# A fused convolution and state-space kernel on one core: TensorE runs the chunk states ahead of the image projection, and the next exponents ahead of the carried products

## The chip, the cores and the metric

The kernel runs on one core of one Trainium2 chip. The metric is the device time of one execution in microseconds (us), as a median over runs. Lower is better.

## What is computed

The input is eight images of 128 channels and 128 x 128 pixels. Two layers follow each other.

Layer 0 stacks four shifted copies of the image and the image itself, runs three depthwise convolutions over the 640 channels (a scale, a 3x3 with dilation 8, a 3x3 with dilation 12), adds them, maps the 640 channels to 128 and adds the input again.

Layer 1 is a gated block. Its trunk, cut to what matters here:

```
o  = silu(depthwise3x3(lin1(x)))               # 128 channels
s  = o as a sequence of tokens @ fc_in         # 32 features for each token
y1 = mamba2(s);  y2 = flip(mamba2(flip(s)))    # forward and backward
o  = (y1 + y2) @ fc_out, normalised over the batch
x  = sigmoid(conv4(o)) * x + x
```

with, for each direction of `mamba2`,

```
z, x, B, C, dt = split(s @ W_in);  x, B, C = silu(causal_conv1d(x, B, C))
h[t] = exp(dt*A) * h[t-1] + dt*x[t] (outer) B[t]      # a 64 x 64 state
y[t] = h[t] . C[t] + D * x[t]
y    = rmsnorm(y * silu(z)) @ W_out
```

## The kernel before, in words

The program has three stages. The first computes the convolutions of layer 0 channel by channel and spills them. The last applies the batch normalisation and the gate. The change is in the middle stage, and so is all that the prediction speaks of.

The middle stage works on tiles of 512 tokens (four image rows), 32 tiles for each image. It is a software pipeline. In batch round `b` the front half `t` works on image `b`, and the back half `g` on image `b - 1`, both in the same step; `z` is `g` of one step earlier (`g.on(1)`), for work that runs one step late. So there are eight rounds with a front half (the first has no back half), and a ninth, called the tail, with a back half only. In the tail the projections of the seven earlier images, `past(g, k0, k1)`, fill TensorE. Between rounds every engine runs a serial preparation, `pre` or `after`.

Each engine has its own `step(t, g)`, which writes its work in a fixed order. `run` (line 406) calls it for the steps of a round: six written out, twenty in a loop of two steps per turn, and the rest written out. The engines meet only in counting semaphores: `pe.wait_ge(t1_done, ...)` holds the next instruction of TensorE, and with it all that TensorE has behind it.

TensorE's step before: `exponents(g)` (L1395 to L1397), `inputs(g)` (the products for B and C, L1360, six matmuls into bank `pb[0]` and six into `pb[1]`; then the token products, L1364 and L1369), `pointwise(t, 0)` (L1313, L1314), `pairs(g)` (transposes L1376, scores L1385), `pointwise(t, 1)` (L1316 to L1321), `lin(t)`, the image projection (L1329), `chunk_states(g)` (L1408), `turned(z)` (transposes L1454), `products(g)` (L1420), `fc(t)` (L1338), and last `carried(g)` (L1430), the product of C with the states carried in from earlier chunks.

VectorE's step: `carried_part(z)` (L1128, the tile `t1`, reads what `carried` wrote), five taps of the depthwise convolution (L1033), `norm(z)` (L1140, L1142), `scaled_x` (L1096), one tap, `scaled_b` (L1100), `mixes` (L1106), a tap and the sum of taps (L1038), `take_conv` (L1010), `states(g)` (L1116, eight operations in a chain, one for each chunk), `rest_of_s(t)` (L1044, reads what `fc` wrote and waits for ScalarE's first copy of it), `sums(g)` (L1122, two operations, the tile `t2`).

ScalarE's step: exponentials (L834), silu of B and C (L819, L821), `squares(z)` (L839), silu of the tokens (L826, L829), `smooth` (L806), `take_lin` (L780), `take_y` (L844), `late(t)` (L813, the copy of what `fc` wrote), borders, and the first two taps (L798). GpSimd makes the gated output (L698, L701), its norm (L706, L708) and the steps for the exponents (L692).

The chain of waits round a step is this: `chunk_states` releases `states`, `states` releases `carried`, `carried` releases `t1`, and `t1` releases the next step's `inputs`, since the bank `pb[1]` and a part of `pb[2]` that `inputs` overwrites hold what `t1` reads. The bank `pb[0]` is free as soon as `t2` is done.

Of the kernel before, what the change touches and what calls it, by code (L numbers as in the profile page):

```python
# [107 lines left out]
def program(nc, a):  # L108
    with ExitStack() as ctx:
# [5 lines left out]
        def sem(name):  # L115
            s = ctx.enter_context(nc.semaphore(name))
            sems.append(s)
            return s
# [252 lines left out]
        t1_done = sem("t1_done")  # L371
# [525 lines left out]
        def _(dve):  # L897
# [220 lines left out]
            def sums(g):  # L1118
                dve.wait_ge(yi_done, g.count())
                dve.wait_ge(yz_done, g.back(1).count())  # L1120
                for d in range(2):
                    dve.scalar_tensor_tensor(t2[:, :, d, :], xs[:, :, d, :], dskip[:, d:d + 1],  # L1122
                                             pb[0][:].rearrange("p (m d q) -> p m d q", m=M, d=2)[:, :, d, :], ALU.mult, ALU.add).then_inc(t2_done, 1)
# [7 lines left out]
            def past(g, k0, k1):  # L1131

                for k in range(k0, min(k1, B - 1)):
                    i = g.v * (2 * (B - 1)) + (g.c * (B - 1) + k)
                    dve.wait_ge(o3_done, i + 1)
                    dve.bn_stats(stats[:, bass.ds(i, 1), :].rearrange("p a s -> p (a s)"), past_bank[k % 3][:]).then_inc(st3_done, 1)
# [7 lines left out]
            def step(t, g):  # L1144
                z = g and g.on(1)
                g = g and g.on(0)
                tail = g and not t
                if z:
                    carried_part(z)
                if t:  # L1150
                    block_conv(t, 2, 7)
                if tail:
                    past(g, 0, 1)
                if z:
                    norm(z)
                if g:
                    scaled_x(g)
                if t:
                    block_conv(t, 7, 8)
                if g:  # L1160
                    scaled_b(g)
                if tail:
                    past(g, 1, 2)
                if g:
                    mixes(g)
                if t:
                    block_conv(t, 8, 10)
                    take_conv(t)
                if tail:
                    past(g, 2, 4)  # L1170
                if g:
                    states(g)
                if t:
                    borders(t)
                if tail:
                    past(g, 4, 6)
                if t:
                    rest_of_s(t)
                if g:
                    sums(g)  # L1180
                if tail:
                    past(g, 6, B - 1)

            run(dve, step, pre)


# [37 lines left out]
        def _(pe):  # L1224
# [98 lines left out]
            def lin(t):  # L1323
                u = t.on(2)
                if u:
                    pe.wait_ge(x1_done, u.count())
                    pe.wait_ge(sl_done, t.at(5).count())
                    pe.wait_ge(o1_done, t.at(3).count())
                    mm(misc_bank[:], lin1[:], x1[u.slot][:], start=True, stop=True).then_inc(lin_done, 1)  # L1329
# [13 lines left out]
            def dir_rows(d):  # L1343
                return slice(d * DS, (d + 1) * DS)
# [7 lines left out]
            def inputs(g):  # L1352
                pe.wait_ge(s4_loaded[g.slot], g.dma(4))
                pe.wait_ge(t2_done, g.back(1).count(2))
                pe.wait_ge(t1_done, g.back(1).count())
                passes = ((0, 0), (0, 1), (1, 0))
                for k in range(2):
                    for n, (hw, hs_) in enumerate(passes):
                        for d in range(2):
                            ins = mm(pb[k][dir_rows(d), :], wbc_h[:, hw, d, k * DS:(k + 1) * DS], s4[g.slot][d][:, hs_, :], start=n == 0, stop=n == 2)  # L1360
                ins.then_inc(bc_done, 1)
                pe.wait_ge(h_done, g.back(1).count(K))
                for m in range(0, M, 2):
                    mm(xz[:, m:m + 2, :, 0, :], ones_h[:], cbx_h[:].unsqueeze(1).to_broadcast([DS, 2, 2, DI]), start=True, stop=False, skip_group_check=True)  # L1364
                for m in range(M):
                    for d in range(2):
                        o = (2 * (m % 2) + d) * P
                        for n, (hw, hs_) in enumerate(passes):
                            ins = mm(pb[2 + m // 2][:, o:o + P], s4[g.slot][d][:, hs_, m * P:(m + 1) * P], wtok_h[:, hw, d, :],  # L1369
                                     start=False, stop=m % 2 + d == 2 and n == 2, skip_group_check=True)  # L1370
                ins.then_inc(tok_done, 1)
# [17 lines left out]
            def exponents(g):  # L1389
                pe.wait_ge(m_done, g.back(1).count())  # L1390
                pe.wait_ge(ynT_done, g.back(2).count())
                for d, mask in enumerate((gt_h, lt_h)):
                    out = ex_bank[:, d * M * CH:(d + 1) * M * CH]
                    pe.wait_ge(am_done, g.count(2, d + 1))
                    mm(out, ident_h[:], neg[d][:].rearrange("p m t -> p (m t)"), start=d == 0, stop=False, skip_group_check=True)  # L1395
                    mm(out, mask[:], am[d][:, 0].rearrange("p m t -> p (m t)"), start=False, stop=False, skip_group_check=True)
                    mm(out, mask[:], am[d][:, 1].rearrange("p m t -> p (m t)"), start=False, stop=d == 1, skip_group_check=True).then_inc(d_done, 1)  # L1397
# [59 lines left out]
            def step(t, g):  # L1457
                z = g and g.on(1)
                g = g and g.on(0)
                tail = g and not t  # L1460
                if g:
                    exponents(g)
                    inputs(g)
                if t:
                    pointwise(t, 0)
                if tail:
                    past(g, 0, 2)
                if g:
                    pairs(g)
                if t:  # L1470
                    pointwise(t, 1)
                    lin(t)
                if tail:
                    past(g, 2, 4)
                if g:
                    chunk_states(g)
                if tail:
                    past(g, 4, 5)
                if z:
                    turned(z, g or z)  # L1480
                if tail:
                    past(g, 5, 6)
                if g:
                    products(g)
                if t:
                    fc(t)
                if tail:
                    past(g, 6, B - 1)
                if g:
                    carried(g)  # L1490

            def after(b):
                last = Tile(b, b * NT, 0, -1)
# [115 lines left out]
```

## Time and profile before

| | |
|---|---|
| median of 3 runs | 6770.54 us (6763.34 to 6772.06) |
| the profiled execution's own time | 6756.68 us |
| span of its trace | 6754.9 us |
| TensorE matmul busy | 5743.2 us, 85% of the span |
| VectorE busy | 4610.0 us, 68% |
| ScalarE busy | 3576.7 us, 53% |
| GpSimd busy | 2390.1 us, 35% |
| mean granted TensorE clock | 0.939 of full speed |

The shares are means over three stages with different limits, so they don't tell what bounds the middle stage. For that the trace has to be read in a single step of the pipeline.

### The profile page before, as it was taken

The page shows a single profiled execution, that of the slowest core. Times are in us where ns is not written, and L with a number is a line of the kernel's source. Part 1 is how long each engine was busy: PE and PEld are TensorE (multiplying, and loading weights), DVE is VectorE, ACT ScalarE, POOL GpSimd, SP SyncE. Part 2 cuts the span into 40 slices and gives each one's busy share as a digit, 9 for nine tenths or more (in the row PEclk, how much of TensorE's full clock was granted, in tenths as well). Part 3 has the DMA queues.
Part 4 walks back from the last instruction along what each step waited for, and adds up shares of the span by engine and source line. Part 5 has one row for each costly group of instructions (what it writes and reads, how often), then busy time and mean ns, then how long its engine had stood idle before and what let it go on. Part 6 is the DMA issues. An engine that isn't in the chain of part 4 may idle for free.

```text
span 6754.9 us, 242918 instructions
## 1 busy us (share of the span) xinstructions
PE 5743.2 (85%) x89252; PEld 3197.6 (47%) x89252; DVE 4610.0 (68%) x8970; ACT 3576.7 (53%) x5626; POOL 2390.1 (35%) x3353
## 2 busy tenths in 40 slices
PE   8999999967599879969969978996996996998666
PEld 3444444433255445535535545554553554555222
DVE  4555555535588868868868877886886887666433
ACT  4555555523366556646646655664664664443455
POOL 0000000000066545636636545654563663554000
PEclk9999999988799999989989989998998998999888
DMA  7999999967566556646646645664664664555999
GB/s 282 333 335 333 336 333 335 334 224 171 121 175 174 154 140 176 175 119 177 176 117 177 174 137 156 173 170 121 177 177 117 177 175 141 172 171 157 372 427 413
DMA packets 851837, 1435.81 MB, mean 213 GB/s; under 512 B 106384, under 2 KB 550640, under 8 KB 792944
## 3 DMA queue, kind: packets, MB, share of 16 engines
q1 hardware_dynamic: 851440, 1430.90, 66.1%
q8 instruction: 203, 3.33, 0.2%
q14 instruction: 194, 1.59, 0.1%
HBM read 865.37 MB, written 565.19 MB: 212 GB/s over the span
## 4 chain that ended last, share of the span: by engine, by line
PE 49%; DVE 12%; DMA 8%; issue 6%; ACT 2%; SPq 1%; POOL 1%; DVEq 0%; ACTq 0%; POOLq 0%
PE bank L1360 6%; PE bank L1369 5%; DVE arena L1116 4%; PE bank L1316 4%; DMA result<-arena 4%; PE bank L1313 3%; PE bank L1320 3%; PE bank L1314 3%; PE bank L1329 3%; PE bank L1318 3%; DMA arena<-in_x 2%; PE bank L1408 2%; PE bank L1385 2%; PE bank L1420 2%; DMA arena<-y_spill 2%
## 5 line engine op out<-in xcount | busy, mean ns | idle before, releaser
L1262 PE MATMUL bank<-arena 32*128 32x512 f16 x15360 | 880.4, 375 | 19.6 <-DVE arena L966 10.6
L1033 DVE SCALAR_TENSOR_TENSOR bank<-arena,dww,bank 128x512 f32<-128x512 f32 x1024 | 763.0, 745 | 35.1 <-ACT bank L798 35.1
L1033 DVE SCALAR_TENSOR_TENSOR arena<-arena,dww 128x512 f32<-128x512 f32 x768 | 773.3, 1007 | 0.0
L806 ACT ACTIVATE arena<-arena,dwb 128x512 f32<-128x512 f32 x256 | 184.8, 722 | 1103.7 <-DVE arena L1038 1103.7
L974 DVE TENSOR_SCALAR arena<-bank 128x512 f32<-128x512 f32 x512 | 329.7, 686 | 643.1 <-PE bank L1262 643.1
L698 POOL TENSOR_TENSOR arena<-arena 128x512 f32<-128x512 f32 x256 | 325.4, 1271 | 1090.7 <-DVE arena L1128 1090.7
L1116 DVE SCALAR_TENSOR_TENSOR arena<-arena,bank 128x64 f32<-128x64 f32 x2048 | 574.5, 281 | 188.5 <-PE bank L1408 123.7
L706 POOL TENSOR_TENSOR rs<-ssq,minus_half 128x8 f32<-128x8 f32 x256 | 518.9, 2027 | 471.7 <-DVE ssq L1142 471.7
L1262 PEld LDWEIGHTS bank<-arena 32*128 32x128 f16 x15360 | 370.9, 91 | 516.7 <-issue 108.2
L758 ACT ACTIVATE arena<-bank 128x512 f32<-128x512 f32 x512 | 276.5, 591 | 526.1 <-PE bank L1262 526.1
L658 POOL MEMSET arena<- 128x780 f32 x2 | 1.5, 749 | 1403.8 <-SPq L511 1403.8
L1275 PE MATMUL bank<-arena 32*32 32x512 f16 x15360 | 468.5, 375 | 0.0
L1360 PE MATMUL bank<-arena,wbc_h 128*64 128x512 f16 x3072 | 390.8, 389 | 77.9 <-DVE arena L1128 74.3
L1533 PE MATMUL bank<-arena,wfin 128*128 128x512 f32 x512 | 314.4, 772 | 153.0 <-DMA arena<-y_spill 148.3
L701 POOL TENSOR_TENSOR arena<-arena 128x512 f32<-128x512 f32 x256 | 392.4, 1533 | 20.1
L1369 PE MATMUL bank<-wtok_h,arena 128*128 128x128 f16 x6144 | 388.0, 220 | 0.0
L1219 DVE SCALAR_TENSOR_TENSOR arena<-arena 128x512 f32<-128x512 f32 x256 | 172.5, 691 | 296.0 <-ACT arena L893 170.4
L1313 PE MATMUL bank<-arena,w 128*128 128x512 f32 x512 | 294.5, 658 | 89.3 <-DMA arena<-in_x 88.3
L1369 PEld LDWEIGHTS bank<-wtok_h,arena 128*128 128x128 f16 x6144 | 344.1, 98 | 55.1 <-issue 55.1
L1338 PE MATMUL bank<-arena,fcdt 128*48 128x256 f32 x1024 | 179.8, 431 | 212.7 <-ACT arena L806 198.6
L834 ACT ACT_TABLE_LOAD x248 | 318.2, 1283 | 64.2 <-PE bank L1397 48.0
L819 ACT ACT_TABLE_LOAD x256 | 328.4, 1283 | 4.7
(226 smaller groups left out, 12376.7 us busy)
## 6 DMA issues: line engine op xcount, KB each, us to landing
stack_spill<-arena SPq DMA_DIRECT2D x256, 1024.0 KB, 4.0
arena<-stack_spill SPq DMA_DIRECT2D x257, 512.0 KB
arena<-s_spill SPq DMA_DIRECT2D x1024, 128.0 KB, 3.4
arena<-stack_spill SPq DMA_DIRECT2D x514, 192.0 KB
arena<-y_spill SPq DMA_DIRECT2D x72, 1024.0 KB, 9.7
arena<-center_spill SPq DMA_DIRECT2D x257, 256.0 KB
arena<-in_x SPq DMA_DIRECT2D x257, 256.0 KB
arena<-in_x_planes SPq DMA_DIRECT2D x128, 512.0 KB, 5.2
```

What stands on the lines that cost most here:

```text
L698: pool.tensor_tensor(ysum[:], t1[:], t2[:], ALU.add).then_inc(ysum_done, 1)
L701: pool.tensor_tensor(yz[:], ysum[:], zs[:], ALU.mult).then_inc(yz_done, 1)
L706: pool.tensor_tensor(rs[:], ssq[:], half[:], ALU.pow).then_inc(rs_done, 1)
L819: act.activation(Bs[:], pb[0][:], ACT.Silu, bias=cbB[:, 0:1], scale=1.0 / WSCALE).then_inc(bs_done, 1)
L974: dve.tensor_scalar(ya[ch.slot][:, hb * HB:(hb + 1) * HB, r, :], bank[r][:].rearrange("p (b w) -> p b w", w=W), 1.0 / WSCALE, None, ALU.mu ...
L1033: dve.scalar_tensor_tensor(rows(acc_odd) if j == 7 else sum_j, block_source(u, j), dww[:, j:j + 1], sum_j, ALU.mult, ALU.add).then_inc(dw_ ...
L1116: dve.scalar_tensor_tensor(dst, own[:, k, :], pd[g.slot][:, k:k + 1], pb[2 + k % 2][:, o:o + DI], ALU.mult, ALU.add).then_inc(h_done, 1)
L1262: ins = mm(bank[r][:], tw[g, j * TG:j * TG + 4 * MB], xx[g, bs, XB + COFF[j]:XB + COFF[j] + W], start=n == 0, stop=n == len(work) - 1)
L1275: ins = mm(bank[4 + hb][q * MB:(q + 1) * MB, :], tw[g, j * TG + 4 * MB:(j + 1) * TG], xx[g, hb * HB:(hb + 1) * HB, XB + COFF[j]:XB + COFF[ ...
L1313: mm(out, w4[:, 4, :], y[:, 4], start=True, stop=False)
L1360: ins = mm(pb[k][dir_rows(d), :], wbc_h[:, hw, d, k * DS:(k + 1) * DS], s4[g.slot][d][:, hs_, :], start=n == 0, stop=n == 2)
L1369: ins = mm(pb[2 + m // 2][:, o:o + P], s4[g.slot][d][:, hs_, m * P:(m + 1) * P], wtok_h[:, hw, d, :], start=False, stop=m % 2 + d == 2 and ...
```

## The change

The matmuls and vector operations stay the same. Four places in the order change: in TensorE's step `chunk_states(g)` stands ahead of `lin(t)`; `carried(g)` leaves the end of the step and stands as `carried(z)` in the next one, behind `exponents` and ahead of `inputs`; the wait for `t1_done` in `inputs` moves from ahead of all twelve products to ahead of the last six; and in VectorE's step `sums(g)` stands ahead of `rest_of_s(t)`.

```diff
@@ VectorE, step
                 if tail:
                     past(g, 4, 6)
+                if g:
+                    sums(g)
                 if t:
                     rest_of_s(t)
-                if g:
-                    sums(g)
@@ TensorE, inputs
             def inputs(g):
                 pe.wait_ge(s4_loaded[g.slot], g.dma(4))
                 pe.wait_ge(t2_done, g.back(1).count(2))
-                pe.wait_ge(t1_done, g.back(1).count())
                 passes = ((0, 0), (0, 1), (1, 0))
                 for k in range(2):
+                    if k == 1:
+                        pe.wait_ge(t1_done, g.back(1).count())
                     for n, (hw, hs_) in enumerate(passes):
@@ TensorE, step
                 if g:
                     exponents(g)
+                if z:
+                    carried(z)
+                if g:
                     inputs(g)
@@
                     pointwise(t, 1)
-                    lin(t)
                 if tail:
                     past(g, 2, 4)
                 if g:
                     chunk_states(g)
+                if t:
+                    lin(t)
@@
                 if tail:
                     past(g, 6, B - 1)
-                if g:
-                    carried(g)
```

On TensorE, in a step of the middle stage, the instructions from the end of `pointwise` to the next `inputs` stood like this before (64x64 rows are one tile's part of a matmul group, REGISTER_ALU rows compute a semaphore's target):

```order
L1321 MATMUL bank<-arena,w 128x4
L1329 MATMUL bank<-arena,lin 128x512
L1408 MATMUL bank<-arena 64x64 x16
L1454 MATMUL bank<-ident,arena 128x128 x4
L1420 MATMUL bank<-arena 64x64 x16
L1425 REGISTER_ALU
L1430 MATMUL bank<-arena 64x64 x16
L1394 REGISTER_ALU
L1395 MATMUL bank<-neg_f,ident_h 128x256
```

In the changed program the same place, with the waits, begins with the chunk states (now L1409):

```order
L1321 MATMUL bank<-arena,w 128x4
L1409 MATMUL bank<-arena 64x64 [waits bw_done,xdt_done,xs_done,z_done]
L1409 MATMUL bank<-arena 64x64 x15
L1329 MATMUL bank<-arena,lin 128x512 [waits o1_done,sl_done,x1_done]
L1455 MATMUL bank<-ident,arena 128x128 [waits m_done,yn_done]
L1455 MATMUL bank<-ident,arena 128x128 x3
L1421 MATMUL bank<-arena 64x64 [waits bw_done,m_done]
L1421 MATMUL bank<-arena 64x64 x15
```

The projection L1329 has moved behind the chunk states, and the carried products no longer end the step. They stand behind the exponents (L1396 to L1398), and the products of B and C (L1361) now fall into two halves with a wait each:

```order
L1396 MATMUL bank<-neg_b,ident_h 128x256 [waits am_done]
L1397 MATMUL bank<-arena,mask_lt_h 128x256
L1398 MATMUL bank<-arena,mask_lt_h 128x256
L1426 REGISTER_ALU
L1431 MATMUL bank<-arena 64x64 [waits h_done]
L1431 MATMUL bank<-arena 64x64 x15
L1361 MATMUL bank<-arena,wbc_h 64x512 [waits t2_done,s4_loaded1]
L1361 MATMUL bank<-arena,wbc_h 64x512 x5
L1361 MATMUL bank<-arena,wbc_h 64x512 [waits t1_done]
L1361 MATMUL bank<-arena,wbc_h 64x512 x5
```

The first six products now ask for `t2` and the loaded input only, and the last six for `t1`.

On VectorE, behind the last of the eight state operations (L1116), the two sums and the rest of `s` change places; before:

```order
L1116 SCALAR_TENSOR_TENSOR arena<-arena,bank 128x64
L1043 ISA
L1044 TENSOR_TENSOR arena<-bank,arena 112x256
L1122 SCALAR_TENSOR_TENSOR arena<-arena,dskip,bank 128x4x64 x2
L1128 TENSOR_TENSOR arena<-bank,arena 128x512
```

and in the changed program:

```order
L1116 SCALAR_TENSOR_TENSOR arena<-arena,bank 128x64
L1122 SCALAR_TENSOR_TENSOR arena<-arena,dskip,bank 128x4x64 x2
L1043 ISA
L1044 TENSOR_TENSOR arena<-bank,arena 112x256
L1128 TENSOR_TENSOR arena<-bank,arena 128x512
```

L1122, which makes `t2`, no longer stands behind L1044, which needs what `fc` wrote.

## Rows read from the trace of the kernel before

**Rows 1.** The page: busy time by engine, and the granted clock in 40 slices

```profile
PE 5743.2 (85%) x89252; PEld 3197.6 (47%) x89252; DVE 4610.0 (68%) x8970; ACT 3576.7 (53%) x5626; POOL 2390.1 (35%) x3353
PEclk9999999988799999989989989998998998999888
```

**Rows 2.** First starts of the norm (L1140): one round, and the tail

```profile
L1140 DVE TENSOR_REDUCE ssq<-arena x32: 672/686/689, 1855.9 to 2335.3; 128x8 f32<-128x512 f32 x32
...
L1140 DVE TENSOR_REDUCE ssq<-arena x32: 667/669/686, 5754.8 to 6225.4; 128x8 f32<-128x512 f32 x32
```

**Rows 3.** Waits of the whole span: us in total, times, longest

```profile
DVE ssq L1140 <- ACT arena L839: 208.8, 211, 3.8
...
PE bank L1430 <- DVE arena L1116: 156.1, 224, 1.9
...
DVE arena L1116 <- PE bank L1408: 123.7, 217, 1.0
...
PE bank L1360 <- DVE arena L1128: 74.3, 158, 0.8
...
PE bank L1395 <- issue: 31.5, 72, 0.8
```

**Rows 4.** Timeline, TensorE, one step: start us, us, instructions [idle before]

```profile
2051.43 0.28 PE L1395 MATMUL bank<-neg_f,ident_h 128*128 128x256 bf16 x1 [0.43 <-issue]
...
2052.18 1.49 PE L1360 MATMUL bank<-arena,wbc_h 128*64 128x512 f16 x12
...
2061.23 1.10 PE L1329 MATMUL bank<-arena,lin 128*128 128x512 f32 x2
...
2062.26 0.69 PE L1408 MATMUL bank<-arena 64*64 64x64 f32 x32
...
2064.55 0.64 PE L1338 MATMUL bank<-arena,fcdt 128*48 128x256 f32 x4
...
2065.81 0.69 PE L1430 MATMUL bank<-arena 64*64 64x64 f32 x32 [0.61 <-DVE arena L1116]
...
2067.72 1.49 PE L1360 MATMUL bank<-arena,wbc_h 128*64 128x512 f16 x12 [0.46 <-DVE arena L1128]
```

**Rows 5.** Timeline, VectorE and ScalarE, the same step

```profile
2049.73 0.38 ACT L813 ACTIVATE arena<-bank 112x256 f16<-112x256 f32 x1 [0.95 <-PE bank L1338]
...
2055.11 0.69 ACT L819 ACTIVATE arena<-bank,cbB 128x512 f32<-128x512 f32 x1
...
2056.93 0.69 DVE L1140 TENSOR_REDUCE ssq<-arena 128x8 f32<-128x512 f32 x1 [0.58 <-ACT arena L839]
...
2061.87 0.74 DVE L1010 SCALAR_TENSOR_TENSOR arena<-bank,cbias,arena 128x512 f32<-128x512 f32 x1
...
2063.16 2.50 DVE L1116 SCALAR_TENSOR_TENSOR arena<-arena,bank 128x64 f32<-128x64 f32 x8 [0.55 <-PE bank L1408]
...
2065.35 0.38 ACT L813 ACTIVATE arena<-bank 112x256 f16<-112x256 f32 x1 [1.04 <-PE bank L1338]
...
2065.77 0.42 DVE L1044 TENSOR_TENSOR arena<-bank,arena 112x256 f16<-112x256 f32 x1
...
2066.11 0.86 DVE L1122 SCALAR_TENSOR_TENSOR arena<-arena,dskip,bank 128x256 f32<-128x256 f32 x2
...
2066.89 0.68 DVE L1128 TENSOR_TENSOR arena<-bank,arena 128x512 f32<-128x512 f32 x1
```

**Rows 6.** Timeline, GpSimd beside two taps of VectorE

```profile
2052.18 1.27 POOL L698 TENSOR_TENSOR arena<-arena 128x512 f32<-128x512 f32 x1 [4.35 <-DVE arena L1128]
...
2052.53 1.47 DVE L1033 SCALAR_TENSOR_TENSOR arena<-arena,dww 128x512 f32<-128x512 f32 x1
...
2058.63 0.75 DVE L1033 SCALAR_TENSOR_TENSOR arena<-arena,dww 128x512 f32<-128x512 f32 x1
```

**Rows 7.** Timeline, TensorE, one step of the tail

```profile
6055.27 1.49 PE L1360 MATMUL bank<-arena,wbc_h 128*64 128x512 f16 x12 [0.84 <-DVE arena L1128]
...
6068.32 0.69 PE L1430 MATMUL bank<-arena 64*64 64x64 f32 x32
```

## The prediction, made before the changed kernel ran

> **What bounds the kernel now.** The page comes first [rows 1]. TensorE's matmuls are busy for 85% of the span and VectorE for 68%, both means over three stages, so neither is yet a bound of the middle stage. The granted clock is near full nearly everywhere, so TensorE's speed isn't in question here.
>
> Then the length of a step. The norm L1140 runs once in each step, 32 times in a round. Its first and last starts give (2335.3 - 1855.9) / 31 = 15.46 us for a step in a round that has both halves, and (6225.4 - 5754.8) / 31 = 15.18 us in the tail [rows 2]. The step shown in detail takes 2067.72 - 2052.18 = 15.54 us from one set of B and C products to the next [rows 4]. Seven rounds of 31 intervals and one tail of 31 are what the change can touch.
>
> Next, who waits for whom inside the step [rows 3, 4]. TensorE, which works almost without a break, stands still at two places. It waits 0.61 us for the last state (L1116) before the carried products, and 0.46 us for `t1` (L1128) before the products of B and C. Over the span these are 156.1 us in 224 waits and 74.3 us in 158. VectorE stands still at two places too: 0.55 us before the states, for the chunk states of TensorE, and 0.58 us before the norm, for ScalarE's squares [rows 5]. So no engine is the bound. A chain that runs to and fro is: chunk states (2062.26), states (2063.16), carried products (2065.81), `t1` (2066.89), products of B and C (2067.72). That is 5.46 us, and TensorE is idle for 0.61 + 0.46 = 1.07 us of them.
>
> **What the change does to each part.** No instruction is added or removed, apart from a wait. I work out how soon a step can follow the last in the new order. The anchor is the start of `fc` (L1338), called F, since TensorE runs without a stop from the B and C products to it.
>
> *TensorE's own path.* From the start of the twelve products to F it takes 2064.55 - 2052.18 = 12.37 us [rows 4]. That sum doesn't change when `lin` and the chunk states swap. The second six begin after half of 1.49, 0.74 us later, so from the second six to F it is 11.63 us. From F on: `fc` 0.64, the exponents 0.75 (2051.43 to 2052.18), then the carried products. These have the shape of the chunk states, and VectorE began 2063.16 - 2062.26 = 0.90 us after those had begun, so I take 0.90 from the carried products' start to `t1`. From `t1` to the products that wait for it is 2067.72 - 2066.89 = 0.83 us [rows 4, 5]. Sum 0.64 + 0.75 + 0.90 + 0.83 = 3.12, and with 11.63 a step of **14.75 us**. In 72 of the 8 x 32 = 256 steps TensorE also stood 31.5 us "for issue" before the exponents [rows 3], one such stop being the 0.43 us in [rows 4]; that place now lies on the path, which adds 31.5 / 256 = 0.12: **14.87 us**. With no wait for `t1` at all it would be 11.63 + 0.74 + 0.64 + 0.75 + 0.69 (the carried products' duration) = 14.45, or 14.57 with the stops. That is the floor.
>
> The Trainium skill, page "Advanced Engine Details and Errata", section "Control Flow Timing", gives about 108 ns for a compare-and-branch, and the stop lies where the loop turns. By it the stops would add some 0.05 us a step in place of 0.12 (an estimate from that page, one turn in two steps). The stop in the row is four times as long where it occurs, and the measurement decides; for the total it is a matter of some 15 us at most.
>
> *The path through ScalarE and VectorE.* From F to ScalarE's copy L813 it is 2065.35 - 2064.55 = 0.80. From that copy to the norm it is 2056.93 - 2049.73 = 7.20 (borders, two taps, exponentials, silus, squares; the norm waited for exactly this) [rows 5]. From the norm on VectorE is busy: its last operation ahead of the states (L1010) ends at 2061.87 + 0.74 = 2062.61, which is 5.68 us, and 0.55 before the states. The swap of chunk states and `lin` lets the states start right there: the chunk states would be 2062.26 - 2061.23 = 1.03 us earlier, and only 0.55 is needed. States 2065.77 - 2063.16 = 2.61, sums 0.78 (2066.11 to 2066.89), rest of `s` 0.34 (2065.77 to 2066.11), then `t1`. So norm to `t1` is 5.68 + 2.61 + 0.78 + 0.34 = 9.41. `t1` to the second six is 0.83, and from there 11.63 to the F after next. One turn of this chain is 0.80 + 7.20 + 9.41 + 0.83 + 11.63 = 29.87 us and spans two steps: **14.93 us** a step. It is a little longer than TensorE's path and sets my number.
>
> *What the pieces cost by themselves.* The carried products now stand in front of B and C, so a late state would hold up everything behind them. By the sum, the last state ends 8.00 + 5.68 + 2.61 - 14.93 = 1.36 us after F, and TensorE comes to the carried products at 0.64 + 0.75 = 1.39 us: level, nothing to spare and nothing lost. `sums` ahead of `rest_of_s` ends `t2` at 1.36 + 0.78 = 2.14 us after F. The first six products want it at 1.39 + 0.69 = 2.08, and they are through long before `t1` lets the second six go (at 3.12 or later), so this costs nothing; in the old order `t2` would be 0.34 later, still covered. `lin` comes 0.7 us later; behind it wait ScalarE's L780 and, in its queue, L844, the copy whose end the next exponents await. ScalarE is idle then, and `turned`, `products` and `fc` still lie between. The silu of B (L819) starts 2055.11 - 2049.73 = 5.38 us after L813, so 6.18 after F, while its products would end at 3.12 + 0.74 = 3.86: covered.
>
> *The tail.* From B and C to the carried products it is 6068.32 - 6055.27 = 13.05 us [rows 7]; less 0.74, plus exponents 0.75, plus 0.90 and 0.83, it is 14.79, with the stops 14.91, against 15.18 now. There is no `lin` to swap.
>
> **The sum.** 15.54 - 14.93 = 0.61 us for 7 x 31 steps is 132 us. The tail gives 0.27 x 31 = 8 us. The first stage, the first round, the preparations between rounds and the gate stage stay. Together 140 us. Against the profiled execution's own time that is 6756.68 - 140 = 6617 us. The median of the runs is 13.9 us above that execution, and against it the forecast is 6770.5 - 140 = **6630 us**.
>
> **The rivals.**
> (1) *The gain is cut in half by a wait that the rows don't show.* The split wait stops TensorE in the middle of a group, and the carried products and the last state meet with nothing to spare. If the turn of the two-step chain is 0.54 us longer than its rows, a step takes 15.2 us, the gain is 0.34 x 217 = 74 us less nothing in the tail, and the time 6697 us. For it: every latency of the new order is borrowed from another place. Against it: the borrowed ones are of the same shapes.
> (2) *More than the sum: the path is TensorE's alone.* If `t1` is ready before the second six want it, the floor of 14.57 holds: 0.97 x 217 = 210, with some 10 in the tail, 6550 us. Half way there is 6590. Against it: `t1` needs the carried products, which now end only 0.74 us ahead of the second six, and `t1` alone takes 0.68 [rows 5]. Only if ScalarE's chain of 7.20 shrinks, and TensorE's stops vanish, is there anything below 14.75.
> (3) *The change doesn't do what it says.* `t1` could be bound by VectorE as before, so that the earlier states are given back in front of the norm, where VectorE waits for ScalarE in 211 steps already [rows 3]. Then the step stays near 15.5 and the time near 6770 us. Against it: ScalarE's chain hangs on `fc`, and `fc` comes earlier with the step.
> (4) *Slower, by the port that GpSimd and VectorE meet at.* A tap that reads two tiles of SBUF takes 0.75 us alone and 1.47 us when GpSimd's L698 started 0.35 us ahead of it [rows 6]. If the new timing put GpSimd's work also over the tap behind the norm and over L1096, each would take up to 0.72 more: the turn of the chain becomes 29.87 + 1.44 = 31.31, a step 15.66, and the time 6770 + 0.12 x 217 = 6796 us. The point from which it decides is an excess of 2 x 15.54 - 29.87 = 1.21 us a turn. Against it: GpSimd's work hangs on `t1` and on the norm, and so keeps its place to those operations. The Trainium skill, page "SBUF — State Buffer", section "Who interferes with whom", calls this pair of ports an exclusive lock; these rows agree with it. By its rule the states (L1116), which read one tile of SBUF and one of PSUM, are free of it, although they now move under GpSimd's L692.
>
> **How the numbers follow.** The likeliest case, the sum as it stands (0.45 to 0.75 us a step, 6600 to 6665 us), gets 0.62. Rival 1 gets 0.19, rival 2 gets 0.08, rival 3 gets 0.04 and rival 4, with other losses, 0.07. The range from 6590 to 6705 us takes in the sum, half of the way to rival 2 and rival 1, and leaves out the rest. A measurement of this kernel tells about 0.2% (13 us) from no change. Faster by more than that: 0.90 (the sum and rivals 1 and 2, with a little of rival 3). Within it: 0.04. Slower: 0.06.
>
> **What the new profile would show.** If the steps are right, the norm's starts lie 14.9 us apart in a round, against 15.46. TensorE waits for `t1` inside the products of B and C, about 0.3 us in each step, and hardly ever for L1116. VectorE's wait for the chunk states is gone, and its wait for ScalarE's squares stays at some 0.5 us. Wrong would be a wait of over 0.3 us ahead of the carried products in each step (rival 1), a wait for ScalarE ahead of the exponents, or taps behind the norm of 1.4 us (rival 4). What would make the total wrong with the steps right is the piece between rounds, if its length depends on how a round ends.

## The result, and the profile after

The changed kernel takes 6580.32 us (median of 4 runs, 6572.74 to 6585.43), against 6769.7 us before (4 runs). The ratio is 0.9721, with a 95% interval of 0.9704 to 0.9738: 189 us, or 2.8%, faster. The forecast was 6630 us with a range of 6590 to 6705. The direction was right. The gain was forecast at 140 us and is 189 us, and the time lies 10 us below the range.

Where the time went shows in the norm's starts, read as in [rows 2]. The changed kernel's first round and its tail:

```profile
L1140 DVE TENSOR_REDUCE ssq<-arena x32: 673/685/687, 1865.0 to 2320.0; 128x8 f32<-128x512 f32 x32
...
L1140 DVE TENSOR_REDUCE ssq<-arena x32: 667/669/687, 5593.9 to 6045.4; 128x8 f32<-128x512 f32 x32
```

The first gives 455.0 / 31 = 14.68 us a step. Over all seven rounds the mean is 14.69, against 15.47 before (the norm's starts of every round, read in both traces). The tail gives 451.5 / 31 = 14.56 against 15.18. So the rounds give 0.785 x 217 = 170 us and the tail 19 us, together 189. (In the two profiled spans the difference is 178.0 us, above all since the first norm comes 9 us later in this one. That start, behind the first round, which waits for transfers, lies between 1855.5 and 1865.0 us in the traces of this study. Each kernel has one trace, so whether the order of the work has a part in it is not shown.)

The page hardly tells it: matmul busy time went from 5743.2 to 5765.0 us, and its share of the span from 85% to 88%, because the span shrank.

```profile
PE 5765.0 (88%) x89252; PEld 3189.0 (48%) x89252; DVE 4580.8 (70%) x8970; ACT 3554.8 (54%) x5626; POOL 2384.6 (36%) x3353
```

The waits tell more. These rows of the changed kernel answer to [rows 3] (L1361 was L1360, L1396 was L1395, L1409 was L1408, L1431 was L1430; PEld is TensorE's weight load):

```profile
DVE ssq L1140 <- ACT arena L839: 192.7, 205, 3.4
...
PEld bank L1361 <- DVE arena L1128: 133.7, 248, 0.8
...
PE bank L1431 <- DVE arena L1116: 21.1, 41, 1.1
...
PE bank L1396 <- issue: 14.3, 63, 0.4
...
DVE arena L1116 <- PE bank L1409: 3.6, 7, 0.5
...
PE bank L1361 <- DVE arena L1128: 1.6, 8, 0.3
```

TensorE's wait for the last state has fallen from 156.1 to 21.1 us, and VectorE's wait for the chunk states from 123.7 to 3.6. What is left of the wait for `t1` shows on the weight loads of L1361 (133.7 us, 248 times in 256 steps), while the matmuls of the first half still run. In the timeline below the second six start 0.88 and 0.94 us after the first six, where half of the unbroken group took 0.74, so TensorE loses 0.14 to 0.20 us there; the prediction gave some 0.3. VectorE still waits for ScalarE's squares, as before.

Two steps of the changed kernel in the timeline, which answer to [rows 4, 5]:

```profile
2594.12 0.64 PE L1338 MATMUL bank<-arena,fcdt 128*48 128x256 f32 x4
...
2594.69 0.28 PE L1396 MATMUL bank<-neg_f,ident_h 128*128 128x256 bf16 x1
...
2594.92 0.38 ACT L813 ACTIVATE arena<-bank 112x256 f16<-112x256 f32 x1 [0.94 <-PE bank L1338]
...
2595.03 0.87 DVE L1122 SCALAR_TENSOR_TENSOR arena<-arena,dskip,bank 128x256 f32<-128x256 f32 x2
...
2595.45 0.69 PE L1431 MATMUL bank<-arena 64*64 64x64 f32 x32
...
2595.81 0.42 DVE L1044 TENSOR_TENSOR arena<-bank,arena 112x256 f16<-112x256 f32 x1
...
2596.07 1.72 PE L1361 MATMUL bank<-arena,wbc_h 128*64 128x512 f16 x12
...
2596.21 0.69 DVE L1128 TENSOR_TENSOR arena<-bank,arena 128x512 f32<-128x512 f32 x1
...
2596.95 0.36 PEld L1361 LDWEIGHTS bank<-arena,wbc_h 128*64 128x64 f16 x6 [0.53 <-DVE arena L1128]
...
2602.11 0.69 DVE L1140 TENSOR_REDUCE ssq<-arena 128x8 f32<-128x512 f32 x1 [0.97 <-ACT arena L839]
...
2607.70 2.49 DVE L1116 SCALAR_TENSOR_TENSOR arena<-arena,bank 128x64 f32<-128x64 f32 x8
...
2608.66 0.64 PE L1338 MATMUL bank<-arena,fcdt 128*48 128x256 f32 x4
...
2609.50 0.28 PE L1396 MATMUL bank<-neg_f,ident_h 128*128 128x256 bf16 x1 [0.20 <-issue]
...
2610.10 0.87 DVE L1122 SCALAR_TENSOR_TENSOR arena<-arena,dskip,bank 128x256 f32<-128x256 f32 x2
...
2610.33 0.69 PE L1431 MATMUL bank<-arena 64*64 64x64 f32 x32
...
2610.88 0.42 DVE L1044 TENSOR_TENSOR arena<-bank,arena 112x256 f16<-112x256 f32 x1
...
2611.02 1.78 PE L1361 MATMUL bank<-arena,wbc_h 128*64 128x512 f16 x12
...
2611.22 0.69 DVE L1128 TENSOR_TENSOR arena<-bank,arena 128x512 f32<-128x512 f32 x1
...
2611.96 0.36 PEld L1361 LDWEIGHTS bank<-arena,wbc_h 128*64 128x64 f16 x6 [0.58 <-DVE arena L1128]
...
2623.63 0.64 PE L1338 MATMUL bank<-arena,fcdt 128*48 128x256 f32 x4
```

The reader can walk the chain of the prediction here: `fc` at 2594.12, the copy L813 at 2594.92, the norm at 2602.11, the states at 2607.70, the sums at 2610.10, L1044 at 2610.88, `t1` at 2611.22, the second six at 2611.96, and `fc` two steps on at 2623.63. That is 29.51 us, and each link has its predecessor's end right ahead of it. From `fc` to `fc` the steps take 14.54 and 14.97 us in turn, 29.51 together. A sum of such links, start to start, always comes to the steps that it spans; what makes this chain the one that sets them is that no link has slack, and s11_tap below puts that to the test.

### The profile page after: what moved, and what is told of

It reads as the page before. It is cut to its first block, busy times and chain, and to the rows that moved or that the text cites. A ratio compares the mean times of both kernels' runs of the same rounds, so it can differ in the third digit from the quotient of the medians.

```text
span 6576.9 us, 242737 instructions
## 1 busy us (share of the span) xinstructions
PE 5765.0 (88%) x89252; PEld 3189.0 (48%) x89252; DVE 4580.8 (70%) x8970; ACT 3554.8 (54%) x5626; POOL 2384.6 (36%) x3353
## 4 chain that ended last, share of the span: by engine, by line
PE 33%; DVE 17%; issue 9%; DMA 9%; ACT 8%; DVEq 1%; SPq 1%; POOL 1%; ACTq 0%; POOLq 0%
DVE arena L1116 4%; PE bank L1370 4%; DMA result<-arena 3%; PE bank L1361 3%; DMA arena<-in_x 3%; PE bank L1316 2%; PE bank L1313 2%; PE bank L1421 2%; PE bank L1320 2%; PE bank L1314 2%; DMA arena<-y_spill 2%; PE bank L1329 2%; PE bank L1318 2%; ACT L834 2%; DVE bank L1033 2%
## 5 line engine op out<-in xcount | busy, mean ns | idle before, releaser
L706 POOL TENSOR_TENSOR rs<-ssq,minus_half 128x8 f32<-128x8 f32 x256 | 518.8, 2026 | 435.9 <-DVE ssq L1142 431.6
L698 POOL TENSOR_TENSOR arena<-arena 128x512 f32<-128x512 f32 x256 | 324.1, 1266 | 934.5 <-DVE arena L1128 934.5
L1116 DVE SCALAR_TENSOR_TENSOR arena<-arena,bank 128x64 f32<-128x64 f32 x2048 | 572.5, 280 | 68.4 <-PE bank L1409 3.6
L1361 PE MATMUL bank<-arena,wbc_h 128*64 128x512 f16 x3072 | 435.3, 394 | 18.9 <-DVE arena L1128 1.6
```

What stands on the lines that cost most here:

```text
L706: pool.tensor_tensor(rs[:], ssq[:], half[:], ALU.pow).then_inc(rs_done, 1)
L1116: dve.scalar_tensor_tensor(dst, own[:, k, :], pd[g.slot][:, k:k + 1], pb[2 + k % 2][:, o:o + DI], ALU.mult, ALU.add).then_inc(h_done, 1)
```

## The experiments

All times are medians, and the ratios are to runs of the kernel before on the same chip: 6761 to 6762 us beside s1 to s13, 6769.7 us beside the change. So the change is compared with the others by its ratio, 0.9721. The step is the one of the first round's norm starts, as in [rows 2].

| kernel | time, us | ratio to before | interval | step, us |
|---|---|---|---|---|
| before | 6761 to 6770 | 1 | | 15.46 |
| the change | 6580.3 | 0.9721 | 0.9704 to 0.9738 | 14.68 |
| s1_swap | 6733.7 | 0.9958 | 0.9941 to 0.9974 | 15.32 |
| s9_sums | 6737.8 | 0.9962 | 0.9948 to 0.9976 | 15.34 |
| s10_swap_sums | 6682.1 | 0.9881 | 0.9864 to 0.9897 | 15.10 |
| s2_carried_split | 6599.3 | 0.9758 | 0.9741 to 0.9774 | 14.80 |
| s3_no_split | 6721.9 | 0.9940 | 0.9923 to 0.9956 | 15.31 |
| s4_no_sums | 6580.6 | 0.9730 | 0.9714 to 0.9747 | 14.78 |
| s5_no_swap | 6582.7 | 0.9736 | 0.9720 to 0.9753 | 14.73 |
| s6_squares | 6605.1 | 0.9770 | 0.9754 to 0.9786 | 14.89 |
| s7_unroll | 6576.5 | 0.9723 | 0.9710 to 0.9737 | 14.72 |
| s11_tap | 6532.9 | 0.9659 | 0.9646 to 0.9672 | 14.58 |
| s12_tap_unroll | 6539.2 | 0.9670 | 0.9656 to 0.9683 | 14.59 |
| s13_tap_before | 6762.5 | 1.0004 | 0.9995 to 1.0013 | 15.50 |

### The parts one by one, put into the kernel before

**s1_swap.** Only the chunk states ahead of the projection:

```diff
                     pointwise(t, 1)
-                    lin(t)
...
                     chunk_states(g)
+                if t:
+                    lin(t)
```

> The kernel before, with only the chunk states ahead of the image projection. Theory A (new, from the trace of before read again): a step was closed by fc -> ScalarE's copy L813 (0.8 us later, 0.4 long) -> rest of s L1044 -> sums L1122 -> t1 L1128 -> products of B and C, which is 0.80 + 0.42 + 0.34 + 0.78 + 0.83 + 12.37 = 15.54 us. Earlier states don't touch it: the step stays 15.4 to 15.5 us and the time within 15 us of before. Theory B (that of the prediction): the states were held by the chunk states, and starting them 0.55 us sooner shortens each step by 0.3 to 0.5 us: 6660 to 6700 us.

Measured: 28 us faster, far from the 60 to 100 us of theory B and somewhat more than theory A allowed. Its timeline shows what holds the step (F at 2616.82):

```profile
2614.94 2.49 DVE L1116 SCALAR_TENSOR_TENSOR arena<-arena,bank 128x64 f32<-128x64 f32 x8
...
2616.82 0.64 PE L1338 MATMUL bank<-arena,fcdt 128*48 128x256 f32 x4
...
2617.57 0.69 PE L1430 MATMUL bank<-arena 64*64 64x64 f32 x32
...
2617.62 0.38 ACT L813 ACTIVATE arena<-bank 112x256 f16<-112x256 f32 x1 [1.03 <-PE bank L1338]
...
2618.04 0.42 DVE L1044 TENSOR_TENSOR arena<-bank,arena 112x256 f16<-112x256 f32 x1 [0.61 <-ACT arena L813]
...
2618.38 0.86 DVE L1122 SCALAR_TENSOR_TENSOR arena<-arena,dskip,bank 128x256 f32<-128x256 f32 x2
...
2619.16 0.68 DVE L1128 TENSOR_TENSOR arena<-bank,arena 128x512 f32<-128x512 f32 x1
...
2619.99 1.49 PE L1360 MATMUL bank<-arena,wbc_h 128*64 128x512 f16 x12 [0.96 <-DVE arena L1128]
```

The states end at 2617.43, 0.6 us before VectorE can go on. VectorE then stands in front of L1044 for 0.61 us, waiting for ScalarE's copy L813, and sums and `t1` stand behind. The row of the waits over the whole span says the same for every step (the kernel before has 60 such waits, 141.6 us in all: 32 in the first round and the rest in the last four steps of each later one, so none in its steady steps):

```profile
DVE arena L1044 <- ACT arena L813: 259.8, 256, 3.3
```

The 28 us stand in two links of this loop. From the products to the next F it is 12.31 us here (2632.30 in this trace) in place of 12.37, and the copy comes 0.68 us after F in every other step (2602.14 after 2601.46). The steps are 15.37 and 15.48 us in turn.

**s9_sums.** Only the sums ahead of the rest of `s`:

```diff
+                if g:
+                    sums(g)
                 if t:
                     rest_of_s(t)
-                if g:
-                    sums(g)
```

> The kernel before, with only the sums ahead of the rest of s on VectorE. Theory A: the sums no longer wait for ScalarE's copy, but t1 still stands behind states, sums and rest of s, and the states end only 0.1 to 0.2 us before that copy. A step shortens by about 0.1 us: 20 us, 6750 us. Theory B (the order of these two is covered): no change, within 10 us of before.

Measured: 24 us faster, as theory A had it. What the prediction had booked at nothing has a price in the old order.

**s10_swap_sums.** The two diffs above together.

> The kernel before, with both of these, but the carried products still at the end of the step and one wait for all twelve products. Theory A: each alone gives next to nothing, both together take the next chain as the bound, norm -> states -> carried products -> t1 -> products, 8.0 + 8.0 + 0.15 + 0.9 + 0.83 + 12.37 = 30.2 us in two steps, 15.1 a step: 0.35 x 217, some 75 us faster, 6690 us. Theory B, in which the effects of the two parts add up: the sum of the two single gains, whatever these are.

Measured: 79.5 us faster, where the single gains add up to 28 + 24 = 52. Two loops of nearly the same length bound the kernel before. One runs through the chunk states and the states, the other through ScalarE's copy and L1044. Taking one away shows the other.

**s2_carried_split.** Only the carried products in the next step, and the split wait (the diff of the change on TensorE with `lin` left where it was, and none of VectorE).

> The kernel before, with only the carried products moved into the next step and the wait split; projection and sums as before. Theory A: the loop through ScalarE's copy closes on the second six products: 0.80 + 0.42 + 0.34 + 0.78 + 0.80 + 11.67 = 14.8 us a step, so this part alone brings nearly all: 6590 to 6610 us. Theory B: without the earlier states the carried products wait for them and half of the gain is missing: 6660 to 6690 us.

Measured: 162 us faster, the greater part of the change. The step is 14.80 us, as worked out from the loop through the copy with the second six in place of all twelve.

### The parts one by one, taken out of the change

**s3_no_split.**

```diff
                 pe.wait_ge(t2_done, g.back(1).count(2))
+                pe.wait_ge(t1_done, g.back(1).count())
                 passes = ((0, 0), (0, 1), (1, 0))
                 for k in range(2):
-                    if k == 1:
-                        pe.wait_ge(t1_done, g.back(1).count())
```

> The changed kernel with one thing undone: the wait for t1 stands again ahead of all twelve products. Theory A (the step is a loop that closes on the products that wait for t1): carried products 1.33 us after fc begins, t1 0.76 later, products 0.78 later, and then all twelve lie on the path, 12.37 instead of 11.67. 15.24 us a step, some 15.3 with the stops at the loop's turn, against 14.68: 110 to 140 us slower than the changed kernel, 6690 to 6720 us. Theory B (the gain came from the new place of the carried products and of the chunk states): 30 us slower at most.

Measured: 6721.9 us, 2 us above theory A's span, and only 39 us faster than before. s10_swap_sums, which is this kernel with the carried products still at the end of the step, is 79.5 us faster than before. So without the split the move of the carried products costs 40 us, and together with the split it brings some 110 us on top of s10_swap_sums. Its timeline shows why:

```profile
2516.84 0.69 PE L1430 MATMUL bank<-arena 64*64 64x64 f32 x32
...
2517.74 0.69 DVE L1128 TENSOR_TENSOR arena<-bank,arena 128x512 f32<-128x512 f32 x1 [0.29 <-PE bank L1430]
...
2518.57 1.49 PE L1360 MATMUL bank<-arena,wbc_h 128*64 128x512 f16 x12 [1.04 <-DVE arena L1128]
```

`t1` starts 0.90 us after the carried products, the products of B and C 0.83 us after `t1`, and TensorE is idle for 1.04 us in front of them. With the split six of them fill that time. The split by itself, with the carried products at their old place, was not run, so what it would bring there is not known.

**s4_no_sums** (the sums behind the rest of `s` again) and **s5_no_swap** (the projection ahead of the chunk states again):

> The changed kernel with the sums again behind the rest of s. Theory A: the loop fc -> L813 -> L1044 -> sums -> t1 -> second six is 0.80 + 0.42 + 0.34 + 0.78 + 0.78 + 11.67 = 14.79 us, a little over the 14.68 of the changed kernel, as in the run with the carried products and the split alone (14.80): 20 to 25 us slower, 6600 us. Theory B (covered, as the prediction said): within 10 us.

> The changed kernel with the image projection again ahead of the chunk states. Theory A: the states then begin 0.9 us behind the chunk states, 1.4 us ahead of fc, end 1.0 us behind its start, and t1 comes 1.12 later: 2.15 + 0.76 + 11.67 = 14.58 us, under what bounds the step anyway. Within 12 us of the changed kernel, 6575 to 6590 us. Theory B (that of the prediction: the swap lets the states start 0.55 us sooner on the path of two steps): 0.27 us a step, 60 us slower, 6640 us.

Measured: 6580.6 and 6582.7 us, the ratios within 0.0015 of the change's. Neither is worth anything that the times can tell once the other is there. The steps are a little longer in both: over all seven rounds 14.75 us in place of 14.69, which is 14 us over 217 steps, in the direction of theory A for the sums. The ratios give 6 and 10 us, inside their intervals. In s4_no_sums TensorE also waits for `t2` ahead of the first six products (76.0 us in 189 waits); most of that can't lie on the path, since the whole difference is 14 us. With both missing (s2_carried_split) the ratio is 0.9758. The 60 us that the earlier states were to bring are ruled out.

### What bounds the changed kernel

**s6_squares.** On ScalarE the squares stand between the silus of B and C. The silu of C, until here the second half of `inputs(g, 0)`, becomes `inputs(g, 2)`:

```diff
+                elif part == 2:
                     act.wait_ge(in_done, g.back(1).count())
                     act.activation(Cs[:], pb[1][:], ACT.Silu, bias=cbC[:, 0:1], scale=1.0 / WSCALE).then_inc(cs_done, 1)
...
                     squares(z)
                 if g:
+                    inputs(g, 2)
                     inputs(g, 1)
```

> The changed kernel, and on ScalarE the squares stand between the silus of B and of C, so that the norm can start 0.59 us sooner after fc. Theory A (the changed kernel is bound by the chain fc -> ScalarE -> norm -> states -> t1 -> second six over two steps, 29.5 us): it becomes 28.9, 14.45 a step, and TensorE's own path, 14.56 with 0.39 more at every second step, gives 14.6 or so at best: 20 to 45 us faster than the changed kernel, 6535 to 6560 us. Theory C (the stops in TensorE's issue bound it): no change, within 10 us.

Measured: 6605.1 us, slower than the change by some 30 us, so neither theory. The norm does come sooner, 7.41 us after `fc` in place of 7.99. But the silu of C comes 7.28 us after `fc` in place of 6.76, and TensorE stands 0.45 and 0.20 us in turn in front of the scores for it. The silu of the tokens keeps its place (7.85 us after `fc` in both), and VectorE stands 0.38 us in front of `scaled_x` for it. The steps take 14.91 and 15.02 us in turn. The run shortened one chain and lengthened TensorE's own path along with it, and so tells nothing of the first.

**s7_unroll.** TensorE's loop of two steps written out:

```diff
-            run(pe, step, after)
+            run(pe, step, after, lo=24, hi=26)
```

> The changed kernel with TensorE's loop of two steps written out (24 steps written out, two in the loop), so that the loop turns once in a round. Theory A: the stops for issue ahead of the exponents vanish, the steps become equal, but two steps still take the 29.5 us of the chain through ScalarE and VectorE: within 12 us of the changed kernel. Theory C (TensorE's own path with its stops bounds it): 0.15 to 0.2 us a step, 35 to 45 us faster, 6540 us.

Measured: no difference to the change (0.9723). Its steps still take 14.55 and 14.97 us in turn, 29.5 together. So the unequal steps don't come from the loop's turn. The stops ahead of the exponents are all but gone (0.2 us in all, 14.3 in the changed kernel), and its timeline shows what stands in their place:

```profile
2607.68 0.64 PE L1338 MATMUL bank<-arena,fcdt 128*48 128x256 f32 x4
...
2609.34 0.69 PE L1431 MATMUL bank<-arena 64*64 64x64 f32 x32 [0.21 <-DVE arena L1116]
```

The carried products begin 1.66 us after `fc`, now behind a wait for the last state. In the changed kernel, with a stop of 0.20 us ahead of the exponents, they begin 1.67 us after it (2610.33 after 2608.66). The stop took up a wait that is there anyway. TensorE's wait for the last state went from 21.1 us in 41 waits to 34.2 in 105.

**s11_tap.** On VectorE the tap behind the norm stands ahead of it:

```diff
+                if t:
+                    block_conv(t, 7, 8)
                 if z:
                     norm(z)
                 if g:
                     scaled_x(g)
-                if t:
-                    block_conv(t, 7, 8)
```

> The changed kernel, and on VectorE the tap behind the norm stands ahead of it, in the 0.24 to 0.97 us in which VectorE waits for ScalarE's squares. Theory A (the changed kernel is bound over two steps by fc -> L813 0.80 -> norm 7.19 -> t1 9.11 -> second six 0.74 -> fc 11.67 = 29.51 us, which is what two steps take): the piece norm to t1 loses 0.66, and TensorE's own path is next, 14.56 us with 0.3 to 0.4 more where it stops for issue at the loop's turn, 14.70 or so. A gain of up to 15 us, 6565 to 6580 us, and alternate steps stay unequal. Theory C (the stops alone bound it): no change.

Measured: 6532.9 us, ratio 0.9659, 0.6 points below the change. This is theory A's direction and three times its size. In the two profiled spans it is 41 us: about 30 in the steps of the seven rounds (a mean of 14.55 us in place of 14.69), 8 between the rounds and 4 ahead of the first norm. I had added 0.3 to 0.4 us of stops to TensorE's own path, and they aren't there: the trace has none ahead of the exponents, although the loop stands as in the changed kernel. Its timeline:

```profile
2600.11 0.64 PE L1338 MATMUL bank<-arena,fcdt 128*48 128x256 f32 x4
...
2600.69 0.28 PE L1396 MATMUL bank<-neg_f,ident_h 128*128 128x256 bf16 x1
...
2601.45 0.69 PE L1431 MATMUL bank<-arena 64*64 64x64 f32 x32
...
2602.07 0.84 PE L1361 MATMUL bank<-arena,wbc_h 128*64 128x512 f16 x6
...
2602.34 0.69 DVE L1128 TENSOR_TENSOR arena<-bank,arena 128x512 f32<-128x512 f32 x1 [0.22 <-PE bank L1431]
...
2603.09 0.84 PE L1361 MATMUL bank<-arena,wbc_h 128*64 128x512 f16 x6 [0.18 <-DVE arena L1128]
...
2614.76 0.64 PE L1338 MATMUL bank<-arena,fcdt 128*48 128x256 f32 x4
```

From `fc` to `fc` it is 14.65 us, all of it TensorE's path: 0.58, 0.76, 0.89 to `t1` (which now waits for TensorE), 0.75, 11.67. In this stretch the steps take 14.64 and 14.51 us in turn. This is the best version of the study.

**s12_tap_unroll.** Both.

> Both: the tap ahead of the norm, and TensorE's loop written out. Theory A: with both out of the way TensorE's own path through t1 is left, 14.56 us in every step: 0.12 to 0.2 us a step, 25 to 45 us faster than the changed kernel, 6535 to 6555 us, more than the two single gains together. Theory C: the same as with the loop written out alone.

Measured: 0.9670, the same as with the tap alone. It reaches the time of theory A, but not by more than the single gains: there are no stops left to take away.

**s13_tap_before.** The tap ahead of the norm in the kernel before.

> The kernel before, with only the tap ahead of the norm. Theory A (before was bound in each step by the loop fc -> L813 -> L1044 -> sums -> t1 -> products of 15.5 us, which the norm is no part of): no change, within 15 us of before, step 15.4 to 15.5. Theory B (the chain through the norm bound it already, as the prediction had it for the new order): 0.3 us a step, 60 us faster.

Measured: 1.0004, no change. The same edit is worth 0.6 points in the changed kernel and nothing in the one before. So the chain through the norm bounds the first and not the second. In the latter VectorE's wait for the chunk states took up what the norm gave (170.3 us in place of 123.7).

## Why the prediction was wrong

**The direction and the parts' likely bounds were right.** The forecast named two paths for the new order: TensorE's own through `t1`, and the two-step chain through ScalarE, the norm and the states, the second a little longer. Both are there. The trace after and s11_tap, where a shorter way from the norm to the states makes the kernel faster, show that the second binds, and s11_tap shows the first as the next.

**The step that failed is the term of 29.87 us for the turn of the two-step chain: it measured 29.51.** The mechanism holds, and the links were taken too long. Link by link, predicted and measured in the timeline above: `fc` to L813 0.80 and 0.80; to the norm 7.20 and 7.19; to the states 5.68 and 5.59; the states 2.61 and 2.40; sums and rest of `s` 1.12 and 1.12; `t1` to the second six 0.83 and 0.74; from there to `fc` 11.63 and 11.67. Together 29.87 and 29.51, or 0.18 us a step, which is 38 us over 217 steps. More than half is the states' link. I took it as the time from L1116 to L1044 [rows 5]. But the states had ended at 2063.16 + 2.50 = 2065.66, L813 ended at 2065.35 + 0.38 = 2065.73, and L1044 began at 2065.77: a part of the 2.61 us was a wait for ScalarE, too short to be printed as idle. In the changed kernel the sums follow the states after 2.40 us, and in s4_no_sums L1044 itself does, right behind the states as in the kernel before:

```profile
2604.15 2.49 DVE L1116 SCALAR_TENSOR_TENSOR arena<-arena,bank 128x64 f32<-128x64 f32 x8
2606.55 0.42 DVE L1044 TENSOR_TENSOR arena<-bank,arena 112x256 f16<-112x256 f32 x1
```

**The same oversight hid what bounded the kernel before.** The prediction described one chain, through states and carried products. There was a second of the same length: `fc`, L813, L1044, sums, `t1`, products, or 0.80 + 0.42 + 0.34 + 0.78 + 0.83 + 12.37 = 15.54 us, with no slack in a link. s1_swap shows it with 256 waits of L1044 for L813, and s10_swap_sums by a gain above the sum of its parts. The sentence "this costs nothing" about the sums was right in the end (s4_no_sums), but the 0.55 us that the swap was to give are not a gain of their own either (s5_no_swap).

**TensorE's path was too long by 0.22 us.** It was put at 14.87 us and is 14.65 in s11_tap. The 0.12 for stops is not on it: s11_tap has no such stop, and in the changed kernel the stops stand where a wait for the last state would stand without them (s7_unroll). The prediction also took 0.64 us, the duration of `fc`, where the exponents start 0.58 us after it, and 0.83 for the way from `t1` to the products, which took 0.75. The borrowed 0.90 us from the carried products to `t1` was right where `t1` waits for them (0.89). The sentence on the Trainium skill, page "Advanced Engine Details and Errata", section "Control Flow Timing", set a price of a branch against a stop that the trace of s11_tap, with the same loop, doesn't have. No run here shows that price by itself.

**The baseline and the tail.** The baseline of 15.54 was one steady step, while a round's mean is 15.47, since the first and last steps of a round are shorter. After the change the steady pair has 14.75 and the mean 14.69, so the two offsets are equal and cancel. All in all a step gained 0.785 in place of 0.61 us, 38 us over 217 steps, and that is the chain's 0.18. The tail was put at 8 us and gave 19: its step was 14.91 in the forecast and is 14.56. The 0.12 for stops isn't there, and the two borrowed latencies of 0.90 and 0.83 took 0.82 and 0.72 in a step of the tail read in the trace after (carried products at 5909.63, `t1` at 5910.45, the second six at 5911.17). 140 + 38 + 11 = 189.

**The rivals.** Rival 1 didn't occur: TensorE waits for the last state 41 times in all, 21.1 us. Rival 2 named the right side but not the mechanism: it asked for a `t1` that is ready before the second six want it, and their weight loads still wait for it in 248 steps. That 6580 us lies between the sum and its 6550 comes from the shorter links; the range reached only half of the way to it. Rival 3 is ruled out for the change. s1_swap shows something like it for the swap alone, at another place: the earlier states were given back in front of L1044, where VectorE waits for ScalarE's copy. Rival 4 didn't occur: the tap behind the norm kept its length (0.74 and 0.75 us in the changed kernel's timeline), and the states, which now start under L692, take 2.49 us as against 2.50. The tap that the prediction called alone isn't so, before or after:

```profile
2603.08 1.65 POOL L706 TENSOR_TENSOR rs<-ssq,minus_half 128x8 f32<-128x8 f32 x1 [1.98 <-DVE ssq L1142]
...
2603.79 0.74 DVE L1033 SCALAR_TENSOR_TENSOR arena<-arena,dww 128x512 f32<-128x512 f32 x1
```

L706 runs over it, and it costs nothing that can be seen: in s11_tap, where the tap stands clear of L706, it takes 0.74 us too. The Trainium skill, page "SBUF — State Buffer", section "Who interferes with whom", says that a VectorE instruction with two SBUF inputs contends with a GpSimd instruction that reads SBUF. The rows of L698 agree with it (128x512, 1.47 us in place of 0.75). Beside L706, which reads 128x8, the tap's length shows nothing of it.

## What to carry to other kernels

When an operation that needs another engine's result starts within a few hundredths of a microsecond of that engine's end (0.04 us for L1044 behind L813), it may have waited for it, even if the trace prints no idle time: check each link of a chain for a second releaser before its length is used. If two loops of nearly the same length close a step, single edits measure little and their pair measures more than the sum, so parts have to be tried together as well as alone. A wait for several results ahead of a group is worth splitting by what each part of the group really needs: here the whole change brings 39 us without the split and 189 with it.

## What the runs showed of the hardware

A stop "for issue" ahead of TensorE's exponents, 0.43 us in the step read before and 0.20 in the one read after, came in steps of the loop and looked like a cost of it. With the loop written out the stops are gone (s7_unroll, 0.2 us in all) and the kernel takes the same time (a ratio of 0.9723, against the change's 0.9721). In s11_tap they are gone with the loop in place. A dependency from a group of 32 small matmuls to VectorE took 0.89 to 0.90 us from the group's first start where VectorE stood idle for it (s11_tap, s3_no_split), of which 0.69 is the group; in a step of the changed kernel where VectorE was just done with the operation before, it took 0.76 (2595.45 to 2596.21). The way back, from `t1`'s start to the first matmul that waits for it, took 0.83 us where TensorE had stood idle and 0.75 us where the first half of the group had just run (s11_tap). In the changed kernel that wait appears on the weight loads and hardly on the matmuls (133.7 against 1.6 us).
